# Attention and experts in one kernel: the output projection on packed pairs of heads, and the gates stored by another queue

**Profiler page.** The page is one execution under the profiler, slowest core; times in us unless marked ns, Lnnn a source line. Parts: engine busy times, 40 slices in busy tenths (PEclk is TensorE's granted clock), DMA queues, the critical chain, the costliest instruction groups (busy, mean ns, idle before and its releaser), DMA issues.

```text
span 228.0 us, 4094 instructions; the slowest of 8 cores (224.8 to 228.0 us)
## 1 busy us (share of the span) xinstructions
PE 213.2 (94%) x1249; PEld 181.1 (79%) x1249; DVE 182.8 (80%) x385; ACT 171.1 (75%) x359; POOL 170.9 (75%) x227
## 2 busy tenths in 40 slices
PE   7899889987999998999999999999999998999993
PEld 6687668766788896888887898789887886788892
DVE  2888799919885999868895988878796978898963
ACT  2587998846995889858986889758985887689621
POOL 6468795691997999799978999798979996646400
PEclk9999999999999999999999999999999999999999
DMA  4377083869729347573957166764656193950301
GB/s 130 106 184 164 1 167 89 165 131 182 151 66 196 109 86 192 115 158 85 226 125 198 49 132 147 156 155 97 167 114 171 47 208 97 209 134 1 94 1 46
DMA packets 17261, 28.78 MB, mean 126 GB/s; under 512 B 2296, under 2 KB 7128, under 8 KB 17240
## 3 DMA queue, kind: packets, MB, share of 16 engines
q1 hardware_dynamic: 14688, 24.44, 47.2%
q10 hardware_dynamic: 2552, 4.10, 7.0%
HBM read 14.05 MB, written 0.31 MB: 63 GB/s over the span
## 4 chain that ended last, share of the span: by engine, by line
PE 42%; ACT 14%; DMA 12%; DVE 12%; POOL 9%; issue 6%; SPq 3%; ACTq 1%; DVEq 0%; POOLq 0%
PE ps L1018 8%; PE ps L975 7%; PE ps L988 6%; PE ps L929 6%; PE ps L931 5%; PE ps L930 5%; DMA w_raw<-w 4%; ACT prb L608 4%; DVE pT_lo L777 3%; DVE prb L766 3%; ACT pT_hi L619 3%; ACT h_st L584 3%; DVE hid_lo L752 3%; DMA k_c<-k_hi 2%; SPq L349 2%
## 5 line engine op out<-in xcount | busy, mean ns | idle before, releaser
L766 DVE CUSTOM_DVE_ANT_0 prb<-ps,mask 128x1024 f32<-128x1024 f32 (+1 forms) x64 | 52.2, 817 | 18.8 <-PE ps L975 18.2
L619 ACT ACTIVATE pT_hi<-ps 128x256 fp32r<-128x256 f32 (+1 forms) x96 | 47.6, 515 | 22.3 <-PE ps L988 22.2
L608 ACT ACTIVATE prb<-prb,nmax 128x1024 f32<-128x1024 f32 (+1 forms) x64 | 53.1, 830 | 12.4 <-DVE nmax L766 10.9
L777 DVE TENSOR_TENSOR pT_lo<-ps,pT_hi 128x256 fp32r<-128x256 f32 (+1 forms) x96 | 54.1, 592 | 7.0 <-ACT pT_hi L619 5.8
L988 PE MATMUL ps<-ident,prb 128*128 128x128 f32 x320 | 47.8, 274 | 1.2 <-DVE vv L758 1.1
L988 PEld LDWEIGHTS ps<-ident,prb 128*128 128x128 f32 x320 | 38.1, 141 | 7.6 <-DVE vv L758 1.6
L1018 PE MATMUL ps<-pT_hi,vv 128*128 128x512 f32 (+7 forms) x128 | 37.6, 314 | 2.1 <-DVE g_bc L792 2.1
L1018 PE MATMUL ps<-pT_lo,vv 128*128 128x512 f32 (+7 forms) x128 | 35.5, 314 | 0.0
L975 PE MATMUL ps<-k_hi,q_zd 128*128 128x256 f32 (+1 forms) x96 | 30.1, 368 | 1.2 <-DMA k_c<-k_hi 0.7
L752 DVE SCALAR_TENSOR_TENSOR hid_lo<-h_st,rb,hid_hi 128x512 fp32r<-128x512 f32 x32 | 29.7, 934 | 0.0
L975 PE MATMUL ps<-k_c,q_zd 128*128 128x256 f32 (+1 forms) x96 | 29.0, 357 | 0.0
(11 more groups left out here) (142 smaller groups left out, 468.4 us busy)
## 6 DMA issues: line engine op xcount, KB each, us to landing
w_raw<-w SPq DMA_DIRECT2D x16, 256.0 KB, 4.7
q_zd<-q_hi SPq DMA_DIRECT2D x15, 256.0 KB, 3.2
k_c<-k_lo SPq DMA_DIRECT2D x15, 256.0 KB, 3.9
k_c<-k_hi SPq DMA_DIRECT2D x15, 256.0 KB, 4.5
r_bc<-recip_rows ACTq DMA_DIRECT2D x15, 256.0 KB, 4.0
g_bc<-gate_rows SPq DMA_DIRECT2D x9, 256.0 KB, 5.5
q_zd<-q_lo SPq DMA_DIRECT2D x16, 128.0 KB, 3.2
wqk_raw<-w_qk SPq DMA_DIRECT2D x8, 128.0 KB, 5.2
```

Source lines behind the costliest of these rows:

```text
L608: nc.scalar.activation(v, v, ACT.Exp, bias=nmax[:, m], scale=-1.0, accum_out=rsum[:, head % 4, slot:slot + 1]).then_inc(exp_done, 1)
L619: nc.scalar.activation(pT_view(pT_hi[head % 2], unit, c), chunk_view(unit, c), ACT.Copy).then_inc(t_hi, 1)
L766: nc.vector.tensor_tensor_reduce(prb[slot_of(unit)][:, :], score_view(unit), mask[:, NK - n:NK], 1.0, MASKED, ALU.add, ALU.min, nmax[:, m] ...
L777: nc.vector.tensor_tensor(pT_view(pT_lo[head % 2], unit, c), chunk_view(unit, c), pT_view(pT_hi[head % 2], unit, c).bitcast(F32), ALU.subt ...
```

**Old kernel.**

- time, median of two runs: 229.77 us
- the profiled execution's own time: 229.82 us
- its span, slowest core (the cores: 224.8 to 228.0): 228.0 us
- granted TensorE clock, mean of each core: 0.992 to 1.000
- TensorE (PE) busy: 213.2 us, 94%
- VectorE (DVE) busy: 182.8 us, 80%
- ScalarE (ACT) busy: 171.1 us, 75%
- GpSimd (POOL) busy: 170.9 us, 75%
- PE busy from 72 to 192 us (120 us): 118.2 us
- PE busy from 48 to 60 us (12 us): 9.40 us
- DMA engines' busy share from 48 to 60 us: 0.93
- ScalarE's copy of the gates, start and length: 38.96, 0.26 us
- SyncE's four spreads of the second head of pair 1, issued: 39.37 to 42.16 us
- the first scores that need them start: 48.91 us
- a spread's median from issue to landing: 3.2 to 4.5 us
- chain that ended last, by engine: PE 42%, ACT 14%, DMA 12%, DVE 12%, POOL 9%

**Task.**

```python
def attn(x, w_q, w_k, w_v, w_u, b_u):        # EMB 128, 16 heads of 64
    q, k, v = (split_heads(x @ w) for w in (w_q, w_k, w_v))
    dot = einsum('bqhd,bkhd->bhqk', q * scale, k * scale)
    att = softmax(where(causal, dot, -inf))
    out = einsum('bhqk,bkhd->bqhd', att, v).reshape(bs, n, 16 * 64)
    return out @ w_u + b_u

def ffn(x, ...):                             # 8 experts, best 2 of each token
    xn = layernorm(x) * gamma + beta
    probs = softmax(xn @ Wr + br);  scores, idx = top_k(probs, 2)
    full = relu(xn @ W1_e + b1_e) @ W2_e + b2_e          # for every expert e
    output = sum(scores * (full[idx] - c[idx] + c.sum()))
    return x + output

xn = layernorm(x)                            # x: 4 x 1024 x 128, float32
return x + attn(xn, ...) + ffn(xn, ...)
```

**Change tried.** For each head GpSimd now copies rows 64 to 127 of `o_n` down and adds them to rows 0 to 63. The first head of a pair goes to the upper 64 rows of `o_pair` and the second to the lower 64, so that a pair fills 128 rows. Once both are there the pair is split into `op_hi` and `op_lo`, and the projection is three products of 128 rows in place of four. The weights of a pair are loaded once (64 KB) instead of twice (128 KB), with a separate tile for the last pair. The gates are transposed one step sooner (step 4 of the first iteration) and stored by ScalarE's DMA queue; SyncE's queue loads the first expert's gates ahead of the spread of the second head of pair 1, which it used to issue ahead of the store.

```diff
@@ -95,8 +96,8 @@
         pT_hi = [sb(f"pT_hi{i}", [P, PT], F32R) for i in range(2)]
         pT_lo = [sb(f"pT_lo{i}", [P, PT], F32R) for i in range(2)]
         o_n = sb("o_n", [P, NQ])
-        o_1 = sb("o_1", [P, 2, NQ], F32R)
-        o_2 = sb("o_2", [P, 2, NQ], F32R)
+        o_pair, o_low = sb("o_pair", [P, NQ]), sb("o_low", [HD, NQ])
+        op_hi, op_lo = sb("op_hi", [P, NQ], F32R), sb("op_lo", [P, NQ], F32R)
 
         h_st = sb("h_st", [P, 2, NQ])
         hid_hi, hid_lo = sb("hid_hi", [P, FB, NQ], F32R), sb("hid_lo", [P, FB, NQ], F32R)
...
@@ -199,8 +201,8 @@
                     [("pv", 2 * it - 1)] if it else [],
                     hidden[1:2] + ([("v", v)] if more_v else []),
                     hidden[2:3],
-                    hidden[3:4],
-                    [("pv", 2 * it)] + ([] if it else [("gates", 0)]) + more_qk[0:1],
+                    hidden[3:4] + ([] if it else [("gates", 0)]),
+                    [("pv", 2 * it)] + more_qk[0:1],
                     ([("out", it - 1)] if it else []) + ([("v", v + 1)] if more_v else []) + more_qk[1:2] + [("y_first", it)],
                     [("y_second", it)] + more_qk[2:3]][u]
             return [job for job in jobs if job]
...
@@ -316,8 +314,8 @@
 
             def load_wu(pair):
                 if pair:
-                    sp.wait_ge(wu_lo_done, wu_split(pair - 1))
-                sp.dma_start(wu_raw[:, :, :], w_u[pair]).then_inc(ld_wu, 16)
+                    sp.wait_ge(wu_lo_done, pair)
+                sp.dma_start(wu_raw[:, :], w_u[pair]).then_inc(ld_wu, 16)
 
             def load_w1(e):
                 if e:
...
@@ -379,23 +377,21 @@
                     load_w2(it)
                 if nxt:
                     spread(it + 1, 0)
-                if it:
+                if it and nxt:
                     load_wu(it)
+                if it == 1:
+                    sp.dma_start(wu_last[:, :, :], w_last).then_inc(ld_last, 16)
                 if nxt:
                     load_w1(it + 1)
                 if it % 2 and it // 2 + 2 < GROUPS:
                     load_wv(it // 2 + 2)
+                if it == 0:
+                    sp.wait_ge(gT_out, 16)
+                    load_gates(0)
                 if nxt:
                     sp.wait_ge(ld_r, 16 * (2 * it + 1))
                     spread(it + 1, 1)
-                if it:
-                    load_gates(it + 1)
-                if it == 0:
-                    sp.wait_ge(gT_sb, 1)
-                    sp.dma_start(gate_dram, gateT[0:(NX + 1) * QB, :]).then_inc(gT_out, 16)
-                    sp.wait_ge(gT_out, 16)
-                    load_gates(0)
-                    load_gates(1)
+                load_gates(it + 1)
             sp.wait_ge(t_ready, chunk_no(UNITS - QB + 1))
             for i in range(2):
                 sp.dma_start(res[HD * i:HD * (i + 1), :, :], x_t[0:HD, i::2, :]).then_inc(ld_res, 16)
...
@@ -446,14 +442,10 @@
                 pool.wait_ge(ld_wu, 16 * (pair + 1))
                 if pair:
                     pool.wait_ge(out_ready, pair)
-                nc.gpsimd.tensor_scalar(wu_1[:, :, :], wu_raw[:, :, :], 1.0, 1.0, ALU.mult, ALU.mult).then_inc(wu_hi_done, 1)
+                nc.gpsimd.tensor_scalar(wu_hi[:, :], wu_raw[:, :], 1.0, 1.0, ALU.mult, ALU.mult).then_inc(wu_hi_done, 1)
                 pool.wait_ge(wu_hi_done, pair + 1)
-                rows = slice(HD, P)
-                nc.gpsimd.tensor_scalar(wu_2[0:HD, :, :], wu_raw[0:HD, :, :], 1.0, 1.0, ALU.mult, ALU.mult
+                nc.gpsimd.tensor_tensor(wu_lo[:, :], wu_raw[:, :], wu_hi[:, :].bitcast(F32), ALU.subtract
                                         ).then_inc(wu_lo_done, 1)
-                nc.gpsimd.tensor_tensor(wu_2[rows, :, :], wu_raw[rows, :, :], wu_1[rows, :, :].bitcast(F32), ALU.subtract
-                                        ).then_inc(wu_lo_done, 1)
-                pool.wait_ge(wu_lo_done, wu_split(pair))
 
             def split_w1(e):
                 pool.wait_ge(ld_w1, 16 * (e + 1))
...
@@ -500,16 +492,28 @@
                 pool.wait_ge(qk_hi, n + 1)
                 nc.gpsimd.tensor_tensor(lo, src, hi.bitcast(F32), ALU.subtract).then_inc(qk_lo, 1)
 
-            def split_head(head):
+            def sum_head(head):
+
                 pool.wait_ge(o_norm, head + 1)
                 if head >= 2:
-                    pool.wait_ge(out_ready, head // 2)
-                nc.gpsimd.tensor_scalar(o_1[:, head % 2, :], o_n[:, :], 1.0, 1.0, ALU.mult, ALU.mult).then_inc(o_hi, 1)
-                pool.wait_ge(o_hi, head + 1)
-                nc.gpsimd.tensor_scalar(o_2[HD:P, head % 2, :], o_n[0:HD, :], 1.0, 1.0, ALU.mult, ALU.mult).then_inc(o_dup, 1)
-                pool.wait_ge(o_dup, head + 1)
-                nc.gpsimd.tensor_tensor(o_2[0:HD, head % 2, :], o_n[0:HD, :], o_1[0:HD, head % 2, :].bitcast(F32), ALU.subtract
-                                        ).then_inc(o_lo, 1)
+                    pool.wait_ge(op_lo_done, head // 2)
+                if head % 2:
+                    pool.wait_ge(w2_lo_done, head // 2 + 2)
+                else:
+                    pool.wait_ge(w1_lo_done, head // 2 + 2)
+                h = slice(HD * (head % 2), HD * (head % 2 + 1))
+                nc.gpsimd.tensor_scalar(o_low[:, :], o_n[HD:P, :], 1.0, 1.0, ALU.mult, ALU.mult).then_inc(o_moved, 1)
+                pool.wait_ge(o_moved, head + 1)
+                nc.gpsimd.tensor_tensor(o_pair[h, :], o_n[0:HD, :], o_low[:, :], ALU.add).then_inc(o_sum, 1)
+                pool.wait_ge(o_sum, head + 1)
+
+            def split_pair(pair):
+                pool.wait_ge(o_sum, 2 * (pair + 1))
+                if pair:
+                    pool.wait_ge(out_ready, pair)
+                nc.gpsimd.tensor_scalar(op_hi[:, :], o_pair[:, :], 1.0, 1.0, ALU.mult, ALU.mult).then_inc(op_hi_done, 1)
+                pool.wait_ge(op_hi_done, pair + 1)
+                nc.gpsimd.tensor_tensor(op_lo[:, :], o_pair[:, :], op_hi[:, :].bitcast(F32), ALU.subtract).then_inc(op_lo_done, 1)
 
             for h in range(2):
                 nc.gpsimd.memset(q_zd[h][:, 0, :].bitcast(F32), 0.0).then_inc(made, 1)
...
@@ -542,13 +546,14 @@
                     split_qk(5)
                 split_w2(it)
                 if it:
-                    split_head(2 * it - 1)
+                    sum_head(2 * it - 1)
+                    split_pair(it - 1)
                 add_bias_part(it)
                 if it + 2 < PAIRS:
                     split_wqk(it + 2)
                 if nxt:
                     split_w1(it + 1)
-                    split_head(2 * it)
+                    sum_head(2 * it)
                     split_wu(it)
                 if it % 2 and it // 2 + 2 < GROUPS:
                     split_wv(it // 2 + 2)
...
@@ -664,10 +669,6 @@
                         store_recip(unit // QB)
                     for n in put_off(it, u - 1):
                         hidden_hi(n)
-                    if ("gates", 0) in aux_jobs(it, u):
-                        act.wait_ge(gT_ready, 1)
-                        nc.scalar.activation(gateT[0:(NX + 1) * QB, :], ps[0:(NX + 1) * QB, ring_bank("gates", 0), 0:P], ACT.Copy
-                                             ).then_inc(gT_sb, 1)
                     if unit + AHEAD < UNITS:
                         exponent(unit + AHEAD)
                     for kind, n in aux_jobs(it, u):
...
@@ -677,6 +678,12 @@
                             value_hi(n)
                         if kind == "h" and n not in put_off(it, u):
                             hidden_hi(n)
+                        if kind == "gates":
+                            act.wait_ge(gT_ready, 1)
+                            nc.scalar.activation(gateT[0:(NX + 1) * QB, :], ps[0:(NX + 1) * QB, ring_bank("gates", 0), 0:P],
+                                                 ACT.Copy).then_inc(gT_sb, 1)
+                            act.wait_ge(gT_sb, 1)
+                            nc.scalar.dma_start(gate_dram, gateT[0:(NX + 1) * QB, :]).then_inc(gT_out, 16)
                     if unit % QB == 3 and unit < UNITS - 1:
                         load_recip(unit // QB)
 
...
@@ -781,7 +788,7 @@
                 dve.wait_ge(o_ready, head + 1)
                 dve.wait_ge(ld_r, 16 * (head + 1))
                 if head:
-                    dve.wait_ge(o_lo, head)
+                    dve.wait_ge(o_sum, head)
                 nc.vector.tensor_tensor(o_n[:, :], ps[:, head_bank(head), :], r_bc[:, :], ALU.mult).then_inc(o_norm, 1)
 
             def add_expert(e):
...
@@ -1020,18 +1027,15 @@
                 mm.then_inc(o_ready, 1)
 
             def project_out(pair):
-                pe.wait_ge(wu_lo_done, wu_split(pair))
-                pe.wait_ge(o_lo, 2 * (pair + 1))
-                pe.wait_ge(o_dup, 2 * (pair + 1))
+                pe.wait_ge(wu_lo_done, pair + 1)
+                pe.wait_ge(op_lo_done, pair + 1)
                 bank_is_read("out", pair)
-                for h in range(2):
```

(32 more changed lines are left out.)

**Effect.** Change in run time: +1.6%.

The kernel became slower: 233.53 us, the median of 11 runs, against 229.93 us for the kernel before on the same chips (10 runs). The ratio is 1.0159, with a 95% interval of 1.0131 to 1.0187. The forecast was 228.6 us in a range of 226.4 to 230.6.

What follows compares the result with a forecast made beforehand. The prediction took TensorE as the limit where the output projection sits. It summed 1.6 - 0.5 - 0.3 + 0.4 = 1.2 us gained, 229.8 - 1.2 = 228.6 us, range 226.4 to 230.6.

Steps and rivals of the forecast that it cites:

- three products for four: Output projection: each of seven pairs loses one of four TensorE products, 0.24 us each, 1.7 us of work, 1.6 us gained.
- the last projection: Last iteration: the operand was ready only 0.7 us before its product, so 0.5 us may be lost.
- one wait for weights: Second iteration: where the split of the weights ends last on GpSimd, another 0.3 us may be lost.
- the gates would gain 0.4 net: First gates' load: TensorE's 2.06 us loss should go, about 1.6 us come back as a new wait; gain 0.4 us.
- land near 50.5 us: Spreads of the second head, queued behind the gates' load: issued from 43.4 to 46.2 us, landing near 50.5 us.
- the stall would cost 1.6 us: Scores of the second head, started at 48.9 us before: would wait for the late spreads, about 1.6 us.
- The rival that the prediction named: Late spreads meet gate and weight loads, scores stall 4 us, nothing later takes it up: 231 us; no separate chance given.
- GpSimd would be 1.3 us later: GpSimd's work per pair stays level, but its order changes: 1.3 us later after a pair's second head, sooner after the first.
- nearly all of it from the path: Output projection: of the 1.7 us of TensorE work removed, 1.6 us was counted as time gained.
- The 2.06 us that the prediction counted: TensorE's loss after the gates' load from 45.96 us; with ScalarE storing near 39.3 and the load near 43, it should go.
- 118.2 of 120 us busy: Between 72 and 192 us, where the output projection sits: TensorE was taken as the limit.

**Why the prediction was wrong.**

The prediction said that three products for four would gain 1.6 us, that the last projection would lose 0.5 and one wait for weights 0.3, and that the gates would gain 0.4 net: 228.6 us. The kernel took 233.5.

**The main cause** is the order of work in two in-order queues ahead of TensorE, not the amount of it. One is SyncE's: it waits for the stored gates and loads the first expert's ahead of the spreads of the second head of pair 1 (the four copies that lay out that head's queries and keys for the scores). With nothing but these two swapped, the full change took 229.2 us instead of 233.5, 0.4% under the kernel before (ratio 0.9957, interval 0.9926 to 0.9989). The other is GpSimd's: it splits the packed pair ahead of the next q and k weights. With nothing but that split moved behind them, the full change took 230.5 us. So the first is worth 4.3 us and the second 3.0 us within the full change. They are not shares of one sum: where only the packed projection was made, moving the split gave 4.8 us (234.1 to 229.3), and where only the gates' part was made, the order gave 3.4 us (231.5 to 228.1). The kernel with both put right was not run.

**The late spreads.** The prediction saw that the spreads would be issued late, land near 50.5 us and stall the scores of their own head. The landing, 50.8, was right by luck. They were issued from 40.8 to 43.5, not from 43.4 to 46.2, since the gates came back sooner than assumed; but the last one then took 8.0 us to land and not the 4.3 that the prediction leaves, with the DMA engines idle from 40 to 42 us and full from 44 to 48. The stall at their own scores was 0.95 us on the slowest core, and there was none on the others. The step that failed is the sentence after it, that the stall would cost 1.6 us and leave a gain of 0.4. It left out the other reader of these transfers. GpSimd may split the queries and keys of pair 2 only when they have landed, so it stood idle for 6.26 us, the next spreads were issued at 57.34 instead of 52.15, and TensorE waited 2.67 us at 63.85. The rival that the prediction named, late spreads that stall the scores by 4 us, came nearest: it had the late landing, but not the reader through which it cost most, and it stopped at 231 us, with no part for GpSimd's weights.

**The split's place.** The prediction noted that GpSimd would be 1.3 us later after the second head of a pair, and priced it for the last projection and for the second iteration, 0.3 us. That is the second step that failed: it took the one iteration in which TensorE already waited for the next q and k weights (0.5 us), and did not look at the same weights in the others. In the kernel before, the product of these weights started 0.05 or 0.06 us after their split in three of five iterations, and 0.68 and 0.83 us after it in the other two (slowest core). So the delay reached TensorE five times: 4.6 us of waits, 0.2 to 1.4 us each. Moving the split gave 3.0 us back and not 4.6: part of these waits stands in for others. The kernel before had waits of 0.9 us for VectorE ahead of the next q and k product in three of these iterations, and the full change has none.

**The products.** The work saved per pair was as forecast: where the packed projection was made alone and its split stood later, the stretch of five iterations in the middle was 1.0 us shorter than before (124.7 against 125.7), for 5 x 0.24 = 1.2. In the full change with the split later it was 2.0 us shorter, more than the products explain. That it would be "nearly all of it from the path" failed: with the split in its place the stretch was as long as before (125.5).

**The last projection.** The prediction was 0.5 us; the stretch that holds it grew by 1.1 us, with 0.69 us of idle TensorE ahead of the first product. The mechanism was right and the size too small: GpSimd's steps ahead of it took 4.13 us instead of 2.68. The sum and the split are needed at once there, and none of the kernels has them in another order.

**The gates' store by ScalarE** was a gain as forecast. With the spreads kept first, the gates' part alone took 228.1 us against 229.6 for the kernel before; the gain is 1.5 us by these medians and 2.7 us by the ratio (0.9881, interval 0.9800 to 0.9963, four runs). On top of the packed projection it was 5.0 us (234.1 to 229.2). The 2.06 us that the prediction counted was the wait of the slowest core of one execution; four of the eight cores had no such wait. What came with it was not forecast: GpSimd's wait for the second expert's W2, which SyncE loads behind the store. In the two kernels with the packed projection in which SyncE stored the gates GpSimd waited for it on every core, 1.2 to 6.2 us, and in the kernel before on four cores; with the store on ScalarE's queue it did not wait for it on any core.

The Trainium skill, DMA: Bandwidth & Descriptors, in the section "Issuing engines are not separate DMA queues", says that starting transfers from several engines saves only the sequencer's time, which is usually small beside the transfer. In the trace the issue took 1.27 us, against 3.8 us from 42.20 to 45.96 until the next transfer of SyncE's queue: the rest was its wait until the store had landed, ahead of everything behind it in the queue. By that the move saved more here than the time of issuing. That all of the gain comes from this is not shown.

**The reading of the profile** that misled was the busy share. 118.2 of 120 us busy was taken to mean that only TensorE's own work counts there. The Trainium skill, Perfetto Trace Analysis, in the section "Identifying the Most-Contended Engine", says that matmul busy time is a poor measure of how near TensorE is to its limit. No run here measures that limit; what this case shows is that TensorE's busy time fell by 0.8 us while the kernel took 3.6 us more.

What stays open: how the gain of the gates' part divides between the store's queue and the earlier transpose, why the transfers issued from 40.3 us on were not moved until 42 us, and why the wait for W2 in the kernel before was on some cores only.

**What to carry to other kernels.**

Before work is added to an in-order engine, look at the next instructions in its queue and ask how long before their use each one ends; a slack of 0.05 us is no slack, however free the engine looks over the span. When a transfer is delayed, follow every wait on its semaphore, not only the reader that comes to mind: here the second reader, which frees the source buffers, cost more than the first. And a queue's wait for a store delays all that stands behind it: such a store belongs on a queue that has nothing urgent behind it, and the load that follows belongs behind what is urgent.

**What the hardware showed.**

The time from issue to landing depends on what else is under way. The last spread of the second head of pair 1 took 4.2 to 4.5 us over the cores where the spreads were issued first, in the kernel before and in the full change alike, and 5.5 to 8.0 us over the cores where the load of the stored gates stood ahead of them. In the kernel before, GpSimd waited 5.05 and 4.71 us for the second expert's W2 on cores 0 and 1, 2.11 and 0.29 us on two others, and not at all on four; on core 1 the transfer of 256 KB took 9.39 us, against a median of 4.7. With the gates stored by ScalarE and the spreads first, and no packing, no core waited for it, and the cores' spans lay between 223.7 and 226.8 us.

The same instruction has more than one length. GpSimd's scaling of the 128x128 q weights took 0.30 us at 114.48 in the kernel before and 0.62 us at 118.13 after. In this iteration GpSimd took 7.5 us before (108.60 to 116.09) and 9.5 us after (110.58 to 120.05), from its first step on the second head to the end of the weights' split, where the lengths known beforehand had given 1.3 us more. VectorE's subtraction for the hidden layer's remainder, which reads two SBUF tiles, took 934 ns in the mean before and 1059 ns after; it took 1025 to 1080 ns over the cores in the full change with the spreads first, which was 4.3 us faster, so that it is not what the kernel lost. The Trainium skill, GPSIMD Engine Reference, in the section "Specifications", says that GpSimd's SBUF interfaces are shared with VectorE, and that VectorE's instructions with two SBUF inputs contend for them. No run here shows whether that is the reason.
